# A graph layer with routed experts: the one-hots of the last routing batch split between VectorE and GpSimd, with gate and table steps between them

### What is the reference?

```python
x = x + gnn(layernorm(x), edge_attr_64, node_vec1, src, dst, W_self, W_func, W_att)
flat = layernorm(x)                                   # 3125 x 256
probs = softmax(flat @ router_w.T)                    # 8 experts
topk_probs, topk_idx = top_k(probs, 2)
topk_probs = topk_probs / (sum(topk_probs) + 1e-9)
gates = einsum('nk,nke->ne', topk_probs, one_hot(topk_idx, 8))
h = silu(flat @ w1[e].T) * (flat @ w3[e].T)           # 682 wide
x = x + sum over e of gates[:, e] * (h @ w2[e].T)
```

### What does the change do?

In the last batch GpSimd makes the one-hots of chunks 4 and 5, VectorE those of chunks 0 to 3. Four gate steps and the ten steps of the slot table stand one before each pair of VectorE's one-hots, two of them behind the last pair; each waits for its predecessor before it starts, not behind it. The totals that the table needs have a bank region and a semaphore count of their own. The one-hots lie in another region, six chunks deep instead of two, and there are fewer filler matmuls. TensorE takes the chunks in the order 0, 1, 4, 2, 5, 3.

```diff
-ROUTE_RING = 2
+ROUTE_RING = 6
+BY_POOL = 2
+TABLE_STEPS = 10
...
+        hot_row, o = carve(late, o, [ROUTE_RING * CHUNK, 2 * P], fp16)
+        hot_cell, o = carve(late, o, [ROUTE_RING * CHUNK, HALF_CELLS], fp16)
...
+            pool.wait_ge(places_ready, 1)
+            last_b = len(ROUTES) - 1
+            for i in range(CHUNKS_OF[last_b] - BY_POOL, CHUNKS_OF[last_b]):
+                pool.wait_ge(token_psum, chunk_no(last_b, i) - ROUTE_RING + 1)
+                for pair_at, j, at in chunk(last_b, i):
+                    nc.gpsimd.tensor_scalar(hot_row[:, at, :], iota_h, row_of[:, pair_at:pair_at + 1], None, ALU.is_equal)
+                    last = nc.gpsimd.tensor_scalar(hot_cell[:, at, :], iota_h[:, 0:HALF_CELLS], cell_f[:, pair_at:pair_at + 1],
+                                                   token_id[:, j:j + 1], ALU.is_equal, ALU.mult)
+                last.then_inc(onehot_by_pool, 1)
...
-                    stay_busy(20)
-                    for i in range(CHUNKS_OF[b]):
+                    stay_busy(8)
+                    own = CHUNKS_OF[b] - (BY_POOL if b == len(ROUTES) - 1 else 0)
+                    for i in range(own - 1):
                         tokens_of(b, i)
                         stay_busy(3)
-                stay_busy(10)
+                        if i and own + i - 1 < CHUNKS_OF[b] - 0:
+                            tokens_of(b, own + i - 1)
+                            stay_busy(3)
+                    tokens_of(b, own - 1)
+                    stay_busy(3)
+                stay_busy(3)
                 slots_of()
...
                 if b == len(ROUTES) - 1:
-                    totals = ps[5][:, RANK_AT + RB * E:RANK_AT + (RB + 1) * E]
+                    last.then_inc(rank_psum, 1)
+                    totals = ps[2][:, TOTALS_AT:TOTALS_AT + E]
...
+            def between(b, n):
+                if n < 4:
+                    gates_step(b, 4 + n)
+                elif n < 4 + TABLE_STEPS:
+                    table_step(n - 4)
...
-                for q, j, at in chunk(b, i):
+                for m, (q, j, at) in enumerate(chunk(b, i)):
+                    if b == len(ROUTES) - 1:
+                        between(b, i * CHUNK + m)
                     v.tensor_scalar(hot_row[:, at, :], iota_h, row_of[:, q:q + 1], None, ALU.is_equal)
...
+                b = len(ROUTES) - 1
+                own = CHUNKS_OF[b] - BY_POOL
+                first_choice(b)
+                second_choice(b)
+                prefix_of(b)
+                for i in range(4):
+                    gates_step(b, i)
+                ranks_of(b)
                 v.tensor_scalar(dump_p, node_id[:, 0:1], float(DUMP - HALF_ID), None, ALU.add)
...
+                for i in range(own):
+                    one_hots(b, i)
+                for n in range(own * CHUNK, 4 + TABLE_STEPS):
+                    between(b, n)
                 dve.wait_ge(token_psum, sum(CHUNKS_OF) + 1)
```

More of the change, by code:

```diff
@@ L101 @@
 HALF_ID = 1600
+TOTALS_AT = 64
 LATE = max(H + 2 * HPAD + 2 * C + C, KC * NP)
@@ L207, in build @@
         src_in, o = carve(ef, o, [LOADS, KG], i32)
-        hot_cell, o = carve(ef, o, [ROUTE_RING * CHUNK, HALF_CELLS], fp16)
         iota_h, o = carve(ef, o, [2 * P], fp16)
@@ L305, in build @@
         assert o <= rt.shape[1]
-        hot_row, o = carve(xg_words, 0, [ROUTE_RING * CHUNK, 2 * P], fp16)
-        assert o <= RING * TR
         kept, o = carve(acc, 0, [2, P], fp16)
@@ L415, in build @@
         onehot_ready = sem("onehot_ready")
+        places_ready = sem("places_ready")
+        onehot_by_pool = sem("onehot_by_pool")
         token_psum = sem("token_psum")
@@ L1338, in tokens_of @@
             def tokens_of(b, i):
-                pe.wait_ge(onehot_ready, chunk_no(b, i) + 1)
+                by_pool = i - (CHUNKS_OF[b] - BY_POOL) if b == len(ROUTES) - 1 else -1
+                if by_pool >= 0:
+                    pe.wait_ge(onehot_by_pool, by_pool + 1)
+                else:
+                    pe.wait_ge(onehot_ready, chunk_no(b, i) + 1)
                 for q, j, at in chunk(b, i):
                     last = mm(ps[1][0:HALF_CELLS, 0:2 * P], hot_cell[:, at, :], hot_row[:, at, :], start=(b == 0 and q == 0),
-                              stop=(b == len(ROUTES) - 1 and q == 2 * (ROUTES[b][1] - ROUTES[b][0]) - 1))
+                              stop=(b == len(ROUTES) - 1 and q == (CHUNKS_OF[b] - BY_POOL) * CHUNK - 1))
                 last.then_inc(token_psum, 1)
@@ L1544, in _, with linked, settled, link @@
             count = [0]
-            def link(ins):
+            def linked(ins):
                 count[0] += 1
                 ins.then_inc(chain, 1)
+            def settled():
                 dve.wait_ge(chain, count[0])
+            def link(ins):
+                linked(ins)
+                settled()
             v.memset(eps[:, :], EPS)
@@ L1791, in prefix_of, with gates_step, gates_of @@
                 dve.wait_ge(choice_ready, 3 * b + 2)
-            def gates_of(b):
+            def gates_step(b, i):
                 lo, hi, n, lg, over_e, view = tiles_of(b)
                 total, inv = per_tile[:, 2, 0:n], per_tile[:, 3, 0:n]
[L1796 to L1804, removed]
+                settled()
+                if i == 0:
+                    dve.wait_ge(exp_ready, b + 1)
+                    linked(v.tensor_reduce(total, view(ex), AX.X, ALU.add))
+                elif i == 1:
+                    linked(v.reciprocal(total, total))
+                elif i == 2:
+                    linked(v.tensor_tensor(view(shift_l), view(ex), over_e(total), ALU.mult))
+                elif i == 3:
+                    linked(v.tensor_tensor(view(rest), view(shift_l), both[:, :, 0:n].rearrange("p e t -> p t e"), ALU.mult))
+                elif i == 4:
+                    linked(v.tensor_reduce(inv, view(rest), AX.X, ALU.add))
+                elif i == 5:
+                    linked(v.tensor_scalar(inv, inv, 1e-9, None, ALU.add))
+                elif i == 6:
+                    linked(v.reciprocal(inv, inv))
+                elif i == 7:
+                    v.tensor_tensor(gates[:, lo:hi, :], view(rest), over_e(inv), ALU.mult).then_inc(gates_ready, 1)
+            def gates_of(b):
+                for i in range(8):
+                    gates_step(b, i)
             def ranks_of(b):
@@ L1809, in ranks_of @@
                 dve.wait_ge(rank_psum, b + 1)
-                if hi == TILES:
-                    link(v.scalar_tensor_tensor(count_i, ps[5][:, RANK_AT + RB * E:RANK_AT + (RB + 1) * E], float(P - 1), cell_base,
-                                                ALU.add, ALU.subtract))
                 ranks = ps[5][:, RANK_AT:RANK_AT + n * E].rearrange("p (e t) -> p t e", t=n)
@@ L1829, in ranks_of, with table_step @@
                     link(v.tensor_scalar(ends, ends, no_row, None, ALU.add))
+                    v.memset(tick[:, :], 0.0).then_inc(places_ready, 1)
+            def between(b, n):
[3 more added lines that the diff above has]
+                    table_step(n - 4)
+            def table_step(i):
+                settled()
+                if i == 0:
+                    dve.wait_ge(rank_psum, len(ROUTES) + 1)
+                    linked(v.scalar_tensor_tensor(count_i, ps[2][:, TOTALS_AT:TOTALS_AT + E], float(P - 1), cell_base, ALU.add,
+                                                  ALU.subtract))
+                elif i == 1:
+                    linked(v.tensor_scalar(tiles_i, count_i, 7, None, ALU.logical_shift_right))
+                elif i == 2:
+                    linked(v.tensor_copy(e8[:, 0, :], tiles_i))
+                elif i == 3:
+                    linked(v.tensor_scalar(e8[:, 0, :], e8[:, 0, :], 1.0, None, ALU.max))
+                elif i == 4:
+                    linked(v.tensor_tensor_scan(e8[:, 1, :], ones[:, 0:E], e8[:, 0, :], 0.0, ALU.mult, ALU.add))
+                elif i == 5:
+                    linked(v.tensor_tensor(e8[:, 2, :], e8[:, 1, :], e8[:, 0, :], ALU.subtract))
+                elif i == 6:
+                    linked(v.tensor_tensor(at_cell, of_cell, e8[:, 2, :].unsqueeze(1).to_broadcast([P, 2, E]), ALU.mult))
+                elif i == 7:
+                    linked(v.tensor_reduce(pos, at_cell, AX.X, ALU.add))
+                elif i == 8:
+                    linked(v.tensor_tensor(pos, pos, cell_k, ALU.add))
+                elif i == 9:
+                    for h in range(2):
+                        last = v.tensor_scalar(pick[:, h, :], iota_h[:, 0:SLOTS], pos[:, h:h + 1], None, ALU.is_equal)
+                    last.then_inc(pick_ready, 1)
             def one_hots(b, i):
@@ L1840, in route_rest @@
             def route_rest(first):
-                for b in range(first, len(ROUTES)):
+                for b in range(first, len(ROUTES) - 1):
                     first_choice(b)
@@ L1848, in route_rest @@
                         one_hots(b, i)
-                v.tensor_scalar(dump_p, node_id[:, 0:1], float(DUMP - HALF_ID), None, ALU.add)
```

(9 more changed lines are left out.)

### What did one profiled run look like?

How to read it: one execution, slowest core, us unless ns; L and a number is a source line. 1 busy time by engine, 2 the same in 40 slices (tenths; PEclk the granted TensorE clock), 3 DMA queues, 4 the chain that set the end, 5 groups by cost and what they waited for, 6 DMA issues and landing times.

```text
span 1020.1 us, 19279 instructions
## 1 busy us (share of the span) xinstructions
PE 841.9 (83%) x4478; PEld 700.7 (69%) x4479; DVE 629.8 (62%) x2247; ACT 444.9 (44%) x1020; POOL 588.8 (58%) x554
## 2 busy tenths in 40 slices
PE   7865969856766776677568968999999999999995
PEld 7512545545654665566456856899999999999994
DVE  7535565546656677766577869646566565656553
ACT  2123333554565446545644852343434343343331
POOL 1477777777777777777777002635365453645332
PEclk9877989987888789788878999999999999999998
DMA  9886766565554455555554235444343522222221
GB/s 310 272 283 197 219 177 199 139 205 147 148 143 133 137 149 143 133 149 137 142 147 131 62 111 165 122 101 83 85 96 66 128 39 42 42 38 41 37 42 21
DMA packets 81701, 131.61 MB, mean 129 GB/s; under 512 B 21404, under 2 KB 56737, under 8 KB 81137
## 3 DMA queue, kind: packets, MB, share of 16 engines
q0 software_dynamic: 30720, 69.90, 29.0%
q1 hardware_dynamic: 43705, 54.35, 17.1%
q10 hardware_dynamic: 7200, 6.56, 1.9%
HBM read 112.89 MB, written 17.86 MB: 128 GB/s over the span
## 4 chain that ended last, share of the span: by engine, by line
PE 64%; DVE 13%; DMA 7%; issue 6%; POOL 5%; DVEq 2%; ACT 1%; POOLq 0%; ACTq 0%; SPq 0%
PE bank L1480 20%; PE bank L1417 15%; PE bank L1526 8%; DMA early<-ztab,early 6%; POOL early L853 5%; PE bank L1378 4%; PE bank L1514 3%; PE bank L1533 3%; PE bank L1206 2%; PE bank L1286 2%; DVE acc L1990 2%; PE bank L1289 2%; PE bank L1252 1%; DVE early L1933 1%; PE bank L1186 1%
## 5 line engine op out<-in xcount | busy, mean ns | idle before, releaser
L853 POOL DMA_INDIRECT early<-ztab,early x416 | 398.7, 958 | 159.4 <-issue 122.8
L1480 PE MATMUL bank<-split_w,operands 128*128 x1344 | 246.6, 326 | 1.6 <-DVE operands L2132 1.3
L1417 PE MATMUL bank<-early,W 128*128 128x258 f32 x832 | 234.3, 434 | 4.1 <-DVE W L1967 3.6
L1480 PEld LDWEIGHTS bank<-split_w,operands 128*128 128x128 f32 x1344 | 210.0, 189 | 5.6 <-issue 3.5
L1417 PEld LDWEIGHTS bank<-early,W 128*128 128x128 f32 x832 | 172.5, 217 | 52.4 <-issue 21.8
L919 POOL DMA_INDIRECT xg<-ttab,slot_rows x56 | 58.4, 1043 | 220.5 <-DVE late L2173 149.3
L1081 ACT ACTIVATE W<-early 128x128 f32<-128x128 f32 x208 | 91.0, 484 | 124.7 <-PE bank L1417 115.7
L1378 PE MATMUL bank<-ident,early 128*16 128x128 f32 x104 | 24.2, 380 | 125.0 <-DVE early L1950 125.0
L912 POOL DMA_INDIRECT out_rows<-late,slot_rows x56 | 90.4, 1615 | 38.4 <-issue 14.7
L1378 PEld LDWEIGHTS bank<-ident,early 128*16 128x16 f32 x104 | 10.4, 120 | 136.7 <-DVE early L1950 133.4
L1161 ACT ACTIVATE late<-bank 128x384 f32<-128x384 f32 x56 | 27.4, 489 | 172.2 <-PE bank L1480 166.4
(11 more groups left out here) (253 smaller groups left out, 1386.0 us busy)
## 6 DMA issues: line engine op xcount, KB each, us to landing
W<-in_wt SPq DMA_DIRECT2D x26, 512.0 KB, 5.8
W<-in_experts SPq DMA_DIRECT2D x40, 266.5 KB, 2.8
early<-ztab,early POOLq DMA_INDIRECT x416, 2.8
W<-in_experts SPq DMA_DIRECT2D x3, 2132.0 KB, 9.0
early<-in_x SPq DMA_DIRECT2D x26, 128.0 KB, 2.2
early<-ztab SPq DMA_DIRECT2D x25, 128.0 KB, 2.7
early<-in_xt SPq DMA_DIRECT2D x25, 128.0 KB, 3.4
out_rows<-early ACTq DMA_DIRECT2D x25, 128.0 KB, 2.0
```

Source lines behind the costliest of these rows:

```text
L853: nc.gpsimd.indirect_dma_start(out=zg[:, k * KG + c, :], out_offset=None, in_=ztab, in_offset=bass.IndirectOffsetOnAxis(ap=src_here[:, k / ...
L1417: last = mm(ps[2 + k // 2 % 2][:, 0:ZR], prob_hot[:, k % 3, c * P:(c + 1) * P], zg[:, k * KG + c, :], start=(k % 2 == 0 and c == 0), stop= ...
L1480: last = mm(bank[:, 0:n], x[:, (k % 2 * KC + c) * P:(k % 2 * KC + c + 1) * P], split_w[:, bass.ds(at + (part + w + c * H), n)], start=(i = ...
```

### How fast was the old version?

| | before |
| --- | --- |
| median of the timed runs | 1023.49 us |
| the profiled execution | 1021.92 us, span 1020.1 us |
| mean granted TensorE clock | 0.912 |
| PE, DVE, ACT, POOL busy | 83%, 62%, 44%, 58% |
| L919 POOL gather of slots, x56 | 58.4 us, mean 1043 ns |

### What happened to the run time?

The kernel needs nearly the same time, 0.42% more.

| | before | after |
| --- | --- | --- |
| median of 8 runs | 1023.41 us (1021.5 to 1026.15) | 1027.83 us (1024.81 to 1030.16) |
| the profiled execution | 1021.92 us, span 1020.1 us | 1030.16 us, span 1028.0 us |
| mean granted TensorE clock | 0.912 | 0.901 |

The ratio is 1.0042, 95% interval 1.003 to 1.0054: slower by 4.4 us, outside the forecast range. The profiled execution is the slowest of the eight, so its span alone overstates the loss; it is read here stage by stage.

The account below looks back on a forecast made before the run. VectorE was taken to set the pace for some 17 us between message passing and experts. A ceiling of about 3 us saved, less about 1.1 us for interference and clock, left 1.9 us saved: 1021.6 us, between 1019.9 and 1023.7.

Parts of the forecast that it names:

- 3 to 4 us for six pairs: GpSimd's time for the one-hots moved to it: perhaps 0.3 us for the 256-element one, 0.2 for the short one.
- The rest of the sum: Between message passing and experts: ranks 0.9 us earlier, 2.5 us of one-hots off VectorE, table steps 1.4 instead of 3.1 us.
- The other branch: Last token matmuls, ScalarE's copy of 0.38 us and some filler matmuls, ending last near 622.1 us, against 625.02 before.
- VectorE's own part: VectorE's one-hots and table steps ahead of the slot matmul, done near 621.4 us instead of 624.98.
- Interference: GpSimd's one-hots beside VectorE's might exclude each other, returning part of the 2.5 us; about 1.1 us off, clock included.
- The clock: Fewer fillers while TensorE's clock stands at 0.61 to 0.83 may slow late token matmuls; about 1.1 us off, interference included.
- the ranks were read 0.94 us earlier: Ranks start behind the rank matmuls, no longer waiting for gate operations or totals: about 612.7 instead of 613.64, 0.9 us saved.
- the fourteen steps: Steps put between VectorE's one-hots: near 0.1 us each, 1.4 instead of 3.1 us, about 0.6 behind the last one-hot.
- the strongest way to be slower: One-hots serialise, clock stays low, GpSimd's last chunk delays the slots, 30 fillers at half rate: 1025 us; slower 0.05.
- mutual exclusion: VectorE's and GpSimd's one-hots serialise, as when a gather issue beside a VectorE subtraction took 3.06 us against 1.04.

### Why was the prediction wrong?

The forecast was 1.9 us saved; measured were 4.4 us lost (1027.83 against 1023.41 us, ratio 1.0042, interval 1.003 to 1.0054).

The main cause: GpSimd needs 10.6 us for the six pairs that VectorE made in 2.5. Its one-hots run from 616.62 to 627.24 us, and VectorE, done with its own at 623.62 and with its last table steps at 624.17, waits 6.5 us for the slots. With no pair on GpSimd and the rest of the change kept, the kernel took 0.9987 of the time before (0.9976 to 0.9999); with two chunks on it and the old filler matmuls, 1.0025 (1.0013 to 1.0036). Moving the pairs back moved the slot matmul, the first step that needs all one-hots, from 17.71 to 13.74 us behind VectorE's last operation of the expert choice; in the kernel before it stood at 14.21.

- The step that failed: "3 to 4 us for six pairs", taken from an iota of 0.333 us. An iota or a memset was no measure for it. Measured with VectorE idle, the 256-element one-hot costs GpSimd 0.92 us and the 100-element one 0.69, so 9.7 us for six pairs; one operation on 128 elements took 0.60, which makes 2.5 ns an element and 0.28 us of base. With 9.7 in the sum, GpSimd would have begun at the forecast 614.5 us (the ranks at 612.7, and 1.8 us from there to the first one-hot, as before) and ended at 624.2, 2.8 us behind VectorE's forecast 621.4; with the 1.7 us that the slot matmul came behind GpSimd's end at full clock, that is 625.9 against 625.02 before, a loss of 0.9 us. VectorE issues the same two operations 0.20 and 0.21 us apart. The Trainium skill, GPSIMD Engine Reference, section Engine selection, calls one-input elementwise work on GpSimd roughly line-rate. Here a comparison of 256 elements with a constant, which has one input, took GpSimd 0.85 us, and the six pairs took it 9.7 us against VectorE's 2.5; the measurement decides.
- The rest of the sum held in the main. The other branch was forecast to bring the slot matmul near 622.1 us, 11.3 behind the last choice. With no pair on GpSimd, so that 2.5 us of one-hots came back to VectorE, it stood at 13.74, which is that sum. VectorE's own part ended 11.4 us behind the last choice with the change, against a forecast of 10.6.
- Interference was feared as the main risk, and was small. Beside VectorE the six pairs took 10.6 instead of 9.7 us; VectorE's twelve pairs with their steps took 6.60 instead of 6.41 us. They also began 0.4 us later, but with one chunk on GpSimd they did not, and no run shows why. The Trainium skill, SBUF — State Buffer, section SBUF: two separate sides, describes the port pair that GpSimd shares with VectorE, when VectorE uses both of its ports, as a lock held for a whole instruction. No run shows whether VectorE's one-hots use both; the slowest of them beside GpSimd operations of 0.70 to 1.16 us took 0.50 instead of 0.28 to 0.31 us, so in this trace VectorE was not held for the length of one of them.
- The clock was named, and its price was too low. TensorE stood at 0.50 until 628 us, so that the last two chunks and the fillers took 1.5 us longer: in the change with twelve more fillers behind the slot matmul these chunks ran at full clock, and the slot matmul came at 16.22 instead of 17.71. The wait for GpSimd doesn't decide it: it was 2.06 us in both, and of five profiles with the same work up to the slot matmul two had the last two chunks at half clock and three at full. In the profiled run of the change the experts started at half clock too, the first twelve matmuls taking 3.91 instead of 2.36 us, which cost 1.3 us more. Against the kernel before, the change thus loses 2.0 us at the slot matmul with the clock at full and 3.5 with it low. The fewer fillers are not the main cause: the kernel before with the new counts alone took 1.0002 of its time (0.9991 to 1.0012), and the change with the old counts still 1.0025. Whether they add to the loss is not shown.
- Right: the ranks were read 0.94 us earlier (1.89 behind the last choice instead of 2.83; forecast 0.9). Right too: the fourteen steps cost VectorE about 0.1 us each between one-hots; 18 pairs and 13 steps took 8.76 us where 18 pairs alone took 7.53.
- Right in kind, wrong in place: the strongest way to be slower was that GpSimd's last chunk holds the slots back at a low clock. The late chunk and the low clock ahead of the slots are what happened. But it was put down to mutual exclusion, with 1025 us and a chance of 5%, and the 30 fillers behind the slot matmul did not run at half rate: they took 3.44 us, as before.
- Not tested: the order of the chunks. TensorE takes VectorE's last chunk, ready at 623.62 us, behind GpSimd's last, and so reads it only at 628.61, 1.3 us behind the start of GpSimd's (627.29); at full clock this was 0.7 us. With GpSimd's last chunk taken last, the slot matmul could come earlier by about that much, an estimate from these rows. It would not undo the loss of 2.0 us.
- Left open: the span of the profiled run after grew by 7.9 us, of which 1.9 lie ahead of the last choice. Between the profiled runs of this study that point moved by 5.4 us, for kernels that do nearly the same work up to it; for the kernel before and the one with only its filler counts changed, which differ in nothing up to there, it came at 610.81 and 614.53; no run was made on what moves it. Nor was it settled what makes the experts start at half clock in some runs and not in others.

The split brings the slot matmul forward only when GpSimd ends first. With one chunk on it, GpSimd ended 9.44 us behind the last choice and VectorE 12.13, and the slot matmul came at 13.21, 1.0 us ahead of before; in time that was 0.9987 of before (0.997 to 1.0005), no more than with no pair on GpSimd.

### What carries over to other kernels?

Price work that moves to another engine by the same operation, form and width on that engine, not by a memset or an iota. If the trace has no such row, measure one first. Even the dearest arithmetic row would not have done here: a subtraction of two tensors on GpSimd took 4.78 us for 2132 elements in the kernel before (L570), 2.2 ns an element, which makes 4.8 us of the six pairs, half of the measured 9.7. Give the slower engine only as much as it finishes while the faster one does the rest, and look at who ends last: a split whose slow half ends behind the fast one costs more than no split. Look at TensorE's clock in the same stretch too: here the same matmuls ran at half clock in some profiles and at full in others, at a price of 1.5 us.

### What did the runs show of the hardware?

GpSimd took 0.92 us for a tensor and scalar operation on 256 elements, comparison or addition, but 0.61 us for a subtraction of two tensors of that size, 0.40 for a copy and 0.30 for a memset; 16 or 32 bits made no difference at 128 elements (0.60 and 0.61). Two GpSimd operations on 100 elements, both constants in one instruction, took 0.84 us where the form with scalars from memory took 0.69, which I had not expected and did not follow up. Leaving out the two kernels with more GpSimd operations, four of nine profiles with 30 fillers behind the slot matmul started the experts at half clock (3.87 to 3.91 us for twelve matmuls), and five at full clock (2.35 to 2.38), with the same idle time of some 1.5 us in front.
